# Layer 0 attention: scores as one fp32 product per batch instead of three fp32r products of split operands

### What does this kernel compute?

```python
q = (query @ wq).reshape(bs, s, 32, 128).transpose(0, 2, 1, 3)
k = (key @ wk).reshape(bs, s, 8, 128).transpose(0, 2, 1, 3)
q = _rope(q)                      # x * cos + rot * sin
k = _rope(k)
scores = jnp.einsum('bhgqd,bhkd->bhgqk', qg, k) / scale
masked = jnp.where(mask[:, None, None].astype(bool), scores, -1000000000.0)
w = jax.nn.softmax(masked, axis=-1)
out = jnp.einsum('bhgqk,bhkd->bhgqd', w, v)
```

### What was edited?

Only layer 0. The rotated sum is written by VectorE straight into whole fp32 buffers QT0 and KT0, which lie where layer 1 later keeps its split operands; the steps `rope_high` and `rope_low` are gone. The scores of a batch are one fp32 matmul of 128 columns in place of an fp32r matmul of 256 and one of 128. The half u fills bank u alone, and waits for the reading of the same half of the head before. VectorE reads one bank in one addition instead of two in two.

```diff
             evacuate(L0, None, L0.first[0])
             evacuate(L0, None, L0.first[1])
             rows_high(0, range(4, 5))
-            rope_high(L0, None, L0.first[0])
             rows_high(0, range(5, B))
-            rope_high(L0, None, L0.first[1])
             evacuate(L0, None, L0.first[2])
             early(L0, "QB")
             evacuate(L0, None, L0.first[3])
-            rope_high(L0, None, L0.first[2])
-            rope_high(L0, None, L0.first[3])
...
                 if layer.rope and j > 0:
-                    pe.wait_ge(rope_ready, rope_count(layer, i, unit))
+                    pe.wait_ge(rope_sum, rope_count(layer, i, unit))
...
+                if layer is L0:
+                    if not (j == 0 and layer.kind(i) == "first"):
+
+                        pe.wait_ge(masked_ready, layer.soft(i, j, u) - 2)
+                    for t in range(4):
+                        at = (4 * u + t) * S
+                        mm = pe.matmul(score[u][:, t * S:(t + 1) * S], QT0[:, at:at + S], KT0[:, at:at + S], start=True, stop=True)
+                    mm.then_inc(s_filled, 1)
+                    return
                 if u == 1:
 
                     pe.wait_ge(masked_ready, layer.soft(i, j, 0))
-                elif layer is L0 and not (j == 0 and layer.kind(i) == "first"):
-
-                    pe.wait_ge(masked_ready, layer.soft(i, j, 0) - 1)
...
                 p = prod[:, unit[2], :]
-                dve.tensor_tensor(p, p, rot[:, unit[2], :], ALU.add).then_inc(rope_sum, 1)
-
-            def rope_low(layer, i, unit):
-
-                n = rope_count(layer, i, unit)
-                p = prod[:, unit[2], :]
-                hi, lo = destination(layer, unit)
-
-                dve.wait_ge(rope_hi, n)
-                dve.tensor_tensor(lo, p, hi.bitcast(F32), ALU.subtract).then_inc(rope_ready, 1)
+                whole = (KT0 if unit[0] == "K" else QT0)[:, unit[2] * HALF:(unit[2] + 1) * HALF]
+                dve.tensor_tensor(whole, p, rot[:, unit[2], :], ALU.add).then_inc(rope_sum, 1)
...
-                add = neg[:, 4 * u:4 * u + 4, :] if layer is L0 else comb[:, u, :].rearrange("p (b k) -> p b k", b=4)
+                if layer is L0:
+                    dve.tensor_tensor(p4, score[u][:].rearrange("p (b k) -> p b k", b=4), neg[:, 4 * u:4 * u + 4, :],
+                                      ALU.add).then_inc(masked_ready, 1)
+                    dve.wait_ge(masked_ready, layer.soft(i, j, u))
+                    dve.tensor_reduce(nmax[:, u, :], p4, AX.X, ALU.max, negate=True).then_inc(max_ready, 1)
+                    return
+                add = comb[:, u, :].rearrange("p (b k) -> p b k", b=4)
```

More of the change, by code:

```diff
@@ L299, in xattn_ffn_kernel @@
         GT = [v[:, :].rearrange("p (j t) -> p j t", j=4) for v in VO]
+        with ExitStack() as layer0_only:
+            QT0 = layer0_only.enter_context(nc.sbuf_tensor("QT0", [128, T], F32))
+            KT0 = layer0_only.enter_context(nc.sbuf_tensor("KT0", [128, T], F32))
         QT = [sb(f"QT_{p}", [128, T], F32R) for p in ("hi", "lo")]
@@ L374, in xattn_ffn_kernel @@
         rope_sum = sem("rope_sum")
-        rope_hi = sem("rope_hi")
-        rope_ready = sem("rope_ready")
         s_filled = sem("s_filled")
@@ L668, in _ @@
                          mask1.rearrange("b q k -> q b k")).then_inc(mask_in, 16)
-            sp.wait_ge(rope_ready, ROPE_ALL)
+            sp.wait_ge(rope_sum, ROPE_ALL)
             for j in range(2):
@@ L732, in evacuate @@
                     act.activation(destination(layer, unit)[0], as_destination(layer, unit, bank), ACT.Copy).then_inc(hi_done, 1)
-            def rope_high(layer, i, unit):
-                n = rope_count(layer, i, unit)
-                act.wait_ge(rope_sum, n)
-                act.activation(destination(layer, unit)[0], prod[:, unit[2], :], ACT.Copy).then_inc(rope_hi, 1)
             def share_copy(i, unit):
@@ L787, in body @@
                             item(i, last, unit[1])
-                        elif unit[0] == "H":
-                            rope_high(layer, i, unit[1])
                         elif layer is L1 and unit[0] == "PV":
@@ L1044, in scores @@
                 if layer.rope and j > 0:
-                    pe.wait_ge(rope_ready, rope_count(layer, i, unit))
+                    pe.wait_ge(rope_sum, rope_count(layer, i, unit))
                 elif layer.rope:
-                    pe.wait_ge(rope_ready, layer.count(i, ("K", "Q"), None, len(layer.first)) - 1 + u)
+                    pe.wait_ge(rope_sum, layer.count(i, ("K", "Q"), None, len(layer.first)) - 1 + u)
                 elif j > 0:
@@ L1513, in rope_cos @@
                 dve.wait_ge(hi_done, hi_count(layer, i, unit))
-                if not isinstance(n, int) or n > 2:
-                    dve.wait_ge(rope_ready, n - 2)
                 dve.tensor_tensor(prod[:, unit[2], :].rearrange("p (b t) -> p b t", b=4),
@@ L1558, in mask_and_max @@
                 p4 = probs[:, u, :].rearrange("p (b k) -> p b k", b=4)
-                add = neg[:, 4 * u:4 * u + 4, :] if layer is L0 else comb[:, u, :].rearrange("p (b k) -> p b k", b=4)
+                if layer is L0:
[5 more added lines that the diff above has]
+                add = comb[:, u, :].rearrange("p (b k) -> p b k", b=4)
                 s4 = score_both[:].rearrange("p (b e k) -> p b e k", b=4, e=2)
                 dve.tensor_tensor(p4, s4[:, :, 0, :], add, ALU.add).then_inc(half_masked, 1)
-                if layer is L1 and u == 1:
+                if u == 1:
                     inverse_sum(layer, i, j, 0)
-                dve.wait_ge(half_masked, layer.soft(i, j, u))
+                dve.wait_ge(half_masked, layer.soft(i, j, u) - L0.soft_end)
                 dve.tensor_tensor(p4, s4[:, :, 1, :], p4, ALU.add).then_inc(masked_ready, 1)
@@ L1624, in body @@
                             rope_add(layer, i, unit[1])
-                        elif unit[0] == "H":
-                            rope_low(layer, i, unit[1])
                         elif unit[0] == "V" and layer.shared_kv:
@@ L1675, in _ @@
             rope_add(L0, None, L0.first[0])
-            rope_low(L0, None, L0.first[0])
             for b in range(5, B):
@@ L1679, in _ @@
             rope_add(L0, None, L0.first[1])
-            rope_low(L0, None, L0.first[1])
             for unit in L0.first[2:]:
@@ L1683, in _ @@
                 rope_add(L0, None, unit)
-                rope_low(L0, None, unit)
             dve.wait_ge(mask_in, 16)
```

### Where does the old version spend its time?

One profiled execution on the slowest core, in us unless ns is written; L12 is line 12 of the kernel. 1 busy time (PEld: TensorE's weight loads), 2 busy tenths in 40 slices (PEclk: granted clock), 3 DMA queues, 4 the chain that ended last, 5 costly groups with the idle time before them and its releaser, 6 DMA issues.

```text
span 1624.8 us, 26308 instructions
## 1 busy us (share of the span) xinstructions
PE 1570.5 (97%) x8793; PEld 1345.8 (83%) x8793; DVE 1147.3 (71%) x1992; ACT 834.3 (51%) x2156; POOL 638.1 (39%) x427
## 2 busy tenths in 40 slices
PE   4899999999999998998999999999999999999998
PEld 3788888888888886887888988888888888888884
DVE  7778787887878788896565556555665566656676
ACT  5656565666657554434444544454445344534454
POOL 3434444444435335554333333333424242424222
PEclk9999999999999999999999999999999999999999
DMA  5101010110101002001101010101010111111101
GB/s 185 50 27 40 26 43 35 39 39 26 39 26 52 26 14 72 33 14 64 56 28 55 27 55 27 55 29 53 29 53 29 53 33 50 41 41 42 39 1 52
DMA packets 27001, 68.89 MB, mean 42 GB/s; under 512 B 4210, under 2 KB 9780, under 8 KB 26964
## 3 DMA queue, kind: packets, MB, share of 16 engines
q1 hardware_dynamic: 26676, 68.22, 12.6%
q10 hardware_dynamic: 288, 0.20, 0.0%
HBM read 66.31 MB, written 2.10 MB: 42 GB/s over the span
## 4 chain that ended last, share of the span: by engine, by line
PE 56%; DVE 2%; issue 1%; ACT 1%; DVEq 0%; ACTq 0%
PE ring L1009 21%; PE ring L1036 11%; PE ring L1024 10%; PE scores L1064 2%; PE ring L1112 2%; PE turned L1092 2%; PE ring L1285 1%; PE scores L1066 1%; PE ring L1114 1%; PE scores L1268 1%; PE ring L1268 1%; PE turned L1268 1%; PE ring L1309 0%; PE ring L1316 0%; DVE xT_lo L1427 0%
## 5 line engine op out<-in xcount | busy, mean ns | idle before, releaser
L756 ACT ACTIVATE probs<-probs,nmax 128x128 f32<-128x128 f32 x512 | 199.5, 391 | 340.8 <-DVE nmax L1568 340.8
L1036 PE MATMUL ring<-wO_hi,PVO 128*128 128x512 f32 x1024 | 331.6, 397 | 0.5 <-issue 0.5
L1909 POOL TENSOR_TENSOR probs<-probs,rsum 128x512 f32<-128x512 f32 x128 | 133.1, 1040 | 473.0 <-DVE rsum L1578 431.1
L1036 PEld LDWEIGHTS ring<-wO_hi,PVO 128*128 128x128 f32 x1024 | 192.4, 188 | 48.3 <-issue 0.6
L1584 DVE TENSOR_TENSOR xs<-ring,xs 128x512 f32<-128x512 f32 x256 | 171.6, 685 | 67.1 <-PE ring L1036 65.2
L1036 PE MATMUL ring<-wO_lo,PVO 128*128 128x512 f32 x512 | 202.3, 395 | 0.0
L1904 POOL TENSOR_TENSOR rot<-rot,table 128x512 f32<-128x512 f32 x80 | 104.1, 1306 | 116.9 <-ACT rot L730 116.0
L1024 PE MATMUL ring<-wKV_hi,cT_hi 128*128 128x256 f32 x512 | 146.1, 285 | 0.0
L1024 PE MATMUL ring<-wKV_lo,cT_hi 128*128 128x256 f32 x512 | 142.2, 278 | 0.0
L1024 PE MATMUL ring<-wKV_hi,cT_lo 128*128 128x256 f32 x512 | 141.9, 277 | 0.0
L1064 PE MATMUL scores<-KT,QT_hi 128*128 128x256 f32 x512 | 128.5, 328 | 11.8 <-DVE QT_lo L1537 8.4
(11 more groups left out here) (262 smaller groups left out, 4138.8 us busy)
## 6 DMA issues: line engine op xcount, KB each, us to landing
raw<-in_stream SPq DMA_DIRECT2D x111, 512.0 KB, 3.3
xs<-in_x SPq DMA_DIRECT2D x2, 1024.0 KB, 9.0
table<-in_position_bias SPq DMA_DIRECT2D x32, 64.0 KB, 1.8
out<-xs SPq DMA_DIRECT2D x8, 256.0 KB, 2.1
rot<-in_ctx_t SPq DMA_DIRECT2D x1, 512.0 KB, 7.4
prod<-in_ctx_t SPq DMA_DIRECT2D x1, 512.0 KB, 8.2
neg<-in_ctx_t SPq DMA_DIRECT2D x1, 512.0 KB, 8.7
raw<-in_ctx_t SPq DMA_DIRECT2D x1, 512.0 KB, 9.4
```

The lines of the kernel that those rows point to most:

```text
L756: ins = act.activation(p, p, ACT.Exp, bias=nmax[:, u, t:t + 1], accum_out=ssum[:, u, t:t + 1])
L1036: mm = pe.matmul(bank[:], OT[a][:, h, b * S:(b + 1) * S], W["O"][e][:, h * D:(h + 1) * D], start=(h == 0 and k == 0), stop=(h == 1 and k = ...
L1909: pool.tensor_tensor(p, p, rsum[:, u, :].rearrange("p (b a) -> p b a", a=1).to_broadcast([128, 4, S]), ALU.mult).then_inc(p_ready, 1)
```

### What were the times without the change?

| | before |
|---|---|
| time, median of 3 (lowest, highest), us | 1628.98 (1628.04, 1631.03) |
| profiled execution, us | 1626.64 |
| its span, us | 1624.8 |
| TensorE matmul busy (PE) | 1570.5 us, 97% |
| VectorE busy (DVE) | 1147.3 us, 71% |
| ScalarE busy (ACT) | 834.3 us, 51% |
| GpSimd busy (POOL) | 638.1 us, 39% |
| mean granted TensorE clock | 0.993 of full |

### What did the forecast say?

TensorE was taken to bound the kernel where the change acts. Some 5 us less waiting, up to 2 us of clock and unchanged matmul time were summed to about 5.5 us less: 1623.5 us, range 1617 to 1630.

### What happened to the run time?

The edit saved 1.2% of the run time.

| | before | after |
|---|---|---|
| median of 4, us | 1629.49 | 1610.43 |
| lowest, highest, us | 1628.04, 1631.03 | 1609.26, 1611.42 |
| profiled execution, us | 1626.64 | 1609.92 |
| its span, us | 1624.8 | 1608.1 |
| PE busy, us | 1570.5 | 1567.0 |

The ratio of after to before is 0.9876, with a 95% interval of 0.9865 to 0.9888: 1.24% faster, 19 us where 5.5 were forecast and 12 was the edge of the range. Two executions of kernels further down took 3144 and 7125 us, far off their kernels' others, and the medians given there leave them out.

A forecast was written before the change was run, and what follows sets the result against it.

The forecast's parts named there:

- Nearly all of that is off the path, since TensorE doesn't wait for it: Layer 0: removing 80 subtractions and copies and 64 mask additions from VectorE and ScalarE would save almost nothing.
- the waits of the opening: TensorE's three waits for the queries' low part, before the loop and in the first iteration, 8.4 us, would lose some 5.
- The matmul time of the scores: Layer 0's 64 score halves on TensorE, 0.87 us each before, would not change, give or take 3 us.
- The opening: Before the loop and in the first iteration: some 5 us less waiting for queries, up to 2 us back from the clock.
- The other side: Score matmuls in fp32 take 0.29 us per batch, not 0.22: 18 us more, about 1642 us; slower by over 0.2%: 0.13.

### Why was the prediction wrong?

The main cause of the 19 us: VectorE's second mask addition, which the one bank of the fp32 product made needless, stood in the chain that TensorE waited for twice in every loop iteration: VectorE works through it before it makes the low part of the turned probabilities, which the next products read. Putting an addition back in those two places alone cost 10.0 us; in all other places together, 2.0, which is within the noise. The two steps behind the rotated sum (ScalarE's high copy, VectorE's low part) were 6.8 us, nearly all in the opening and the first iteration. The fp32 matmul itself gave nothing: with everything else put back the kernel took 1629.95 us against 1630.34 before.

These parts come to 18.8 us of the 19.1 measured (by the ratios 9.5, 2.4 and 6.5, together 18.4 of 20.2). Each carries about 3 us of uncertainty, so that they add up so closely is in part luck. The loop is firmer: matmul starts paired one by one from the second iteration's first scores to about 600 us, seven iterations on, show 10.1 us less after the change, and 9.7 of them come back with the additions in the two places alone.

- **"Nearly all of that is off the path, since TensorE doesn't wait for it", of the removed mask additions and of the steps behind the sum: this step failed, for the mask additions.** It was inferred from PE being busy for 88.86 of 90 us and from the one large wait, and priced at zero. The waits of before had two further rows, 2.9 us in 7 times and 2.5 us in 7 times, each single one at most 0.4 us, a part of one VectorE operation. A busy share of 98.7% in a stretch of 90 us, a little over one iteration of 74, leaves 1.14 us, and seven iterations of that are some 6.6 us by idle time alone, more than the 5 that I gave the waits of the opening. The row showed it, and I read it as a bound that left nothing. The addition was worth about 10 us.
- **That busy share also hides part of a wait.** The wait before the PV products was 0.42 us as idle time and 0.61 us by the distance of the starts. The Trainium skill, "Perfetto Trace Analysis", § Identifying the Most-Contended Engine, says that the busy share of matmuls is no good measure of how close a kernel is to roofline, as they are pipelined; the trace agrees: 415.34 of 420.00 us busy from 120 to 540 us looks like 1.1% to be had, and the paired starts gave 1.4 us in an iteration of 74, or 1.9%, nearly all of it from the waits.
- **The matmul time of the scores as no change, give or take 3 us: right.** One half took 0.95 or 0.87 us before and 0.81 after from its first start to the next product, but the transposes and products around it took up to 0.08 us longer. With the additions back in the two places, an iteration of eight halves is 0.05 us shorter than before, some 0.4 us for 64 halves, and with all but the matmul put back the kernel's time was that of before within 1.6. Reading the halves alone would have promised several microseconds that are not there.
- **The opening: right in kind, too small in size.** I forecast 5 us of waits and up to 2 of clock, 5.5 in the sum, and the two steps were worth 6.8 when they were put back alone. The waits for queries lost 6.3 (8.4 to 2.1), that for the low part of the normalised rows 1.4 (4.7 to 3.3), and from 40 to 50 us the clock was full where it had been 0.69. I counted the two steps as a delay of 1.41 us between sum and scores and a somewhat shorter VectorE queue. But ScalarE works in order too, and each step also held up what stood behind it there. ScalarE's copy of the first query half out of its bank (`rot<-ring`) stood right behind the high copy of the second key half. It started at 34.27 us before, at 30.12 after, 4.15 us earlier, and at 35.58 with the two steps put back. Before, after, and with the steps back (start us, length us):

```profile
33.62 0.63 ACT L738 ACTIVATE KT<-prod 128x512 fp32r<-128x512 f32 x1 [1.69 <-DVE prod L1528]
34.27 0.59 ACT L729 ACTIVATE rot<-ring 64x512 f32<-64x512 f32 x1
```

```profile
30.12 0.59 ACT L730 ACTIVATE rot<-ring 64x512 f32<-64x512 f32 x1
```

```profile
34.92 0.63 ACT L742 ACTIVATE KT<-prod 128x512 f32<-128x512 f32 x1 [1.69 <-DVE prod L1538]
35.58 0.59 ACT L732 ACTIVATE rot<-ring 64x512 f32<-64x512 f32 x1
```

The Trainium skill, "TensorE: Matmul & The Clock Gate", § Architectural detail, has ScalarE and VectorE as strictly first in, first out; for ScalarE these rows agree.

- **The other side, an fp32 matmul of 0.29 us a batch and 1642 us: not borne out.** The eight records of a half stand 0.11 us apart, 0.22 a batch with full weights, as those with 32 weight columns near the end did (0.11 after the first).

### What carries over to other kernels?

A short wait that comes once in every iteration can cost more than a long one at the start, here about 10 us against 7: multiply each row of waits by what the loop makes of it, and ask of each which single operation in the releasing engine's queue would end it. VectorE had only 71% of the span to do and was last twice an iteration; whether its work is on the path is told by the place, not by the share, and one operation put back in the suspected place alone settled it here. An operation taken out of an in-order queue moves all that stands behind it, so look for the transfer or copy next in the queue and not only for the consumer of the result.

### What did the runs show of the hardware?

The sum of the rotation, 128x512 with both inputs in SBUF, takes 0.68 us alone and far longer beside GpSimd:

```profile
36.80 2.38 POOL L1898 TENSOR_TENSOR wQB_lo<-raw,wQB_hi 128x1024 fp32r<-128x1024 f32 x1
...
36.87 2.85 DVE L1528 TENSOR_TENSOR prod<-prod,rot 128x512 f32<-128x512 f32 x1 [0.68 <-POOL rot L1904]
```

That is before; it lay in the opening's longest wait. Over 120 to 540 us the 56 such sums averaged 0.977 us: the 28 with no GpSimd operation beside them took 0.68, and the 28 that ran beside GpSimd's product with the sine took 1.19 to 1.32, each 0.55 us plus the time of the overlap. The Trainium skill, "GPSIMD Engine Reference", § Specifications, names contention for the shared SBUF interfaces between GpSimd and VectorE operations with two SBUF inputs; these figures agree with it, though no run took GpSimd's work away to show it.

With the matmuls around it counted, a batch of scores cost TensorE about the same as one fp32 matmul of 128 columns (0.22 us) and as two fp32r matmuls of 256 and 128 columns (0.23). With two weight loads each, the loads may set both; no run separates them from the columns.
